# Graph network on one core: another queue for the clearing of the tables and another order of the loads in layer 0

## The diff under test

The four stores that clear `agg_table` are issued by ScalarE, ahead of its first work, in place of SyncE. `load_rest` is cut into eleven parts (LEAD = 11), and one part follows the source and window loads of each of the turns 0 to 10, which are written out; turns 11 to 24 stay a loop. The load of x is three loads of 8 blocks in place of one of 24, so VectorE waits for 64 in place of 32 on `s_x`. The weight loads are dealt out to turns 7 to 10.

```diff
-            sp.wait_ge(s_pool, 1)
-            for k in range(G):
-                sp.dma_start(agg_table[k].rearrange("(p r) f -> p (r f)", p=P), zeros).then_inc(s_clear[k], 16)
-            def load_rest():
-                sp.wait_ge(s_cols, 1)
-                sp.dma_start(rel_table..., rel_rows).then_inc(s_rel, 16)
-                for j, at in enumerate((0, 1, P, P + 1)):
-                    sp.dma_start(ends_i[:, j, :], ...).then_inc(s_edges, 16)
-                sp.wait_ge(s_rel, 16)
-                sp.wait_ge(s_colsv, 1)
-                for n, at in enumerate((1, 0, 2)):
...
-                sp.dma_start(xN[:, 0:FULLB, :], ...).then_inc(s_x, 16)
-                sp.wait_ge(s_pool, 2)
-                sp.dma_start(xN[0:TAILR, FULLB, :], a["x"][FULLB * P:N, :]).then_inc(s_x, 16)
-                for dst, src in weight_loads:
-                    sp.dma_start(dst, src).then_inc(s_wts, 16)
+            def load_rest(turn):
+                if turn == 0:
+                    sp.wait_ge(s_cols, 1)
+                    sp.dma_start(rel_table..., rel_rows).then_inc(s_rel, 16)
+                    for j, at in enumerate((0, 1, P, P + 1)):
+                        sp.dma_start(ends_i[:, j, :], ...).then_inc(s_edges, 16)
+                elif turn <= 3:
+                    if turn == 1:
+                        sp.wait_ge(s_rel, 16)
+                        sp.wait_ge(s_colsv, 1)
+                    n, at = turn - 1, (1, 0, 2)[turn - 1]
+                    for h in range(GHEADS):
+                        sp.dma_start(near_dst[h * ST:(h + 1) * ST, n], ...).then_inc(s_edges, 16)
+                elif turn <= 6:
+                    third = FULLB // 3
+                    b = third * (turn - 4)
+                    sp.dma_start(xN[:, b:b + third, :], ...).then_inc(s_x, 16)
+                    if turn == 6:
+                        sp.wait_ge(s_pool, 2)
+                        sp.dma_start(xN[0:TAILR, FULLB, :], a["x"][FULLB * P:N, :]).then_inc(s_x, 16)
+                else:
+                    for dst, src in weight_loads[turn - 7::LEAD - 7]:
+                        sp.dma_start(dst, src).then_inc(s_wts, 16)
...
-            turns(sp, fetch_sources, load_rest)
+            for i in range(LEAD):
+                for s in range(SLOTS):
+                    fetch_sources(i, s)
+                load_rest(i)
+            with sp.Fori(LEAD, TURNS - 1) as i:
+                for s in range(SLOTS):
+                    fetch_sources(i, s)
+            for s in range(SLOTS):
+                fetch_sources(TURNS - 1, s)
...
+            act.wait_ge(s_pool, 1)
+            for k in range(G):
+                act.dma_start(agg_table[k].rearrange("(p r) f -> p (r f)", p=P), zeros).then_inc(s_clear[k], 16)
             act.wait_ge(s_pool, 5)
             act.wait_ge(s_colsv, 2)
             copy_hotT(a_send, 0, 0)
...
-            dve.wait_ge(s_x, 32)
+            dve.wait_ge(s_x, 64)
```

More of the change, by code:

```diff
@@ L43 @@
 LAG = SPAN + 4
+LEAD = 11
 RING = 25
@@ L409, in _ @@
             sp.dma_start(first_i[0:1, :], a["dst"][1:1 + P * (TILES - 1) + 1:P].rearrange("(o t) -> o t", o=1)).then_inc(s_meta, 16)
-            sp.wait_ge(s_pool, 1)
-            for k in range(G):
-                sp.dma_start(agg_table[k].rearrange("(p r) f -> p (r f)", p=P), zeros).then_inc(s_clear[k], 16)
-            def load_rest():
-                sp.wait_ge(s_cols, 1)
-                sp.dma_start(rel_table.rearrange(by_rows, q=QUARTERS, r=ROWS), rel_rows).then_inc(s_rel, 16)
-                for j, at in enumerate((0, 1, P, P + 1)):
-                    sp.dma_start(ends_i[:, j, :],
-                                 a["dst"][at:at + P * (TILES - 1) + 1:P].rearrange("(o t) -> o t", o=1)).then_inc(s_edges, 16)
-                sp.wait_ge(s_rel, 16)
-                sp.wait_ge(s_colsv, 1)
-                for n, at in enumerate((1, 0, 2)):
+            def load_rest(turn):
+                if turn == 0:
+                    sp.wait_ge(s_cols, 1)
+                    sp.dma_start(rel_table.rearrange(by_rows, q=QUARTERS, r=ROWS), rel_rows).then_inc(s_rel, 16)
+                    for j, at in enumerate((0, 1, P, P + 1)):
+                        sp.dma_start(ends_i[:, j, :],
+                                     a["dst"][at:at + P * (TILES - 1) + 1:P].rearrange("(o t) -> o t", o=1)).then_inc(s_edges, 16)
+                elif turn <= 3:
[3 more added lines that the diff above has]
+                    n, at = turn - 1, (1, 0, 2)[turn - 1]
                     for h in range(GHEADS):
@@ L426, in load_rest @@
                                      a["dst"][at:at + EPAD].rearrange("(c j p) -> j c p", c=NSPAN, j=ST)).then_inc(s_edges, 16)
-                sp.dma_start(xN[:, 0:FULLB, :], a["x"][0:FULLB * P, :].rearrange("(b p) f -> p b f", p=P)).then_inc(s_x, 16)
-                sp.wait_ge(s_pool, 2)
-                sp.dma_start(xN[0:TAILR, FULLB, :], a["x"][FULLB * P:N, :]).then_inc(s_x, 16)
-                for dst, src in weight_loads:
-                    sp.dma_start(dst, src).then_inc(s_wts, 16)
+                elif turn <= 6:
+                    third = FULLB // 3
+                    b = third * (turn - 4)
+                    sp.dma_start(xN[:, b:b + third, :],
+                                 a["x"][b * P:(b + third) * P, :].rearrange("(b p) f -> p b f", p=P)).then_inc(s_x, 16)
+                    if turn == 6:
[4 more added lines that the diff above has]
+                        sp.dma_start(dst, src).then_inc(s_wts, 16)
             def fetch_idx(ns, i, s):
```

## The computation

```python
def _L0_gnn_ref(x, W, b, row, col, vals):        # row = src, col = dst, vals = edge_weight
    support = x @ W
    msgs = support[col] * vals[:, None]
    out = jax.ops.segment_sum(msgs, row, num_segments=N)
    return out + b

x = _layernorm(x + _L0_gnn_ref(x, L0_gnn_W, L0_gnn_b, src, dst, edge_weight), axis=-1)
# then: attention + feed-forward (layer 1), two GATv2 layers with pairnorm (2), attention (3)
```

## Baseline

| what | value |
|---|---|
| time, median of 3 runs | 3494.62 us (3493.48 to 3497.96) |
| the profiled execution: its time, its span | 3499.89 us, 3498.1 us |
| GpSimd, TensorE, VectorE, ScalarE busy | 67%, 66%, 54%, 48% of the span |
| granted TensorE clock, mean | 0.805 |
| chain that ended last, largest parts | GpSimd 25%, issue 12%, TensorE 7% of the span |
| DMA, mean over the span | 129 GB/s |
| DMA, 8 to 26 us: busy share, rate | 0.99, 382 GB/s |
| GpSimd busy, 36 to 60 us and 60 to 100 us | 18.28 us and 20.58 us |

### Profiler output for the unedited kernel

How to read it: one execution, slowest core, us unless ns; L and a number is a source line. 1 busy time by engine, 2 the same in 40 slices (tenths; PEclk the granted TensorE clock), 3 DMA queues, 4 the chain that set the end, 5 groups by cost and what they waited for, 6 DMA issues and landing times.

```text
span 3498.1 us, 59674 instructions
## 1 busy us (share of the span) xinstructions
PE 2320.5 (66%) x13758; PEld 2015.9 (58%) x13758; DVE 1884.9 (54%) x5521; ACT 1669.5 (48%) x3850; POOL 2356.4 (67%) x2132
## 2 busy tenths in 40 slices
PE   3666666664777777665677777567776756777776
PEld 3555555553566666653566666356666645666665
DVE  2222222222366666753467666346676665766676
ACT  2323232231455556542456665436666553665564
POOL 3888888885477777713777774277777606777773
PEclk8655555556899999977888887788898868999998
DMA  8666666664355555404666663366666405555552
GB/s 224 111 103 104 104 103 107 102 100 96 116 151 152 150 152 152 123 1 128 163 153 152 161 153 81 91 159 160 151 156 158 116 0 173 152 153 150 152 156 79
DMA packets 556699, 450.20 MB, mean 129 GB/s; under 512 B 106582, under 2 KB 475393, under 8 KB 556033
## 3 DMA queue, kind: packets, MB, share of 16 engines
q0 software_dynamic: 126464, 191.83, 27.0%
q1 hardware_dynamic: 430080, 256.66, 26.8%
HBM read 395.37 MB, written 52.38 MB: 128 GB/s over the span
## 4 chain that ended last, share of the span: by engine, by line
POOL 25%; issue 12%; PE 7%; DVE 5%; DMA 4%; ACT 1%; DVEq 0%; POOLq 0%; SPq 0%
POOL nodebuf L591 11%; POOL rowbuf L555 9%; POOL rowbuf L591 5%; DMA nodebuf<-xs_table,src_idx 2%; PE psA L1386 2%; PE psA L1390 2%; PE psQ L1398 1%; DVE nodebuf L1034 1%; DMA xd_table<-rowbuf 1%; DVE msg L1017 1%; PE psQ L1506 1%; DMA rowbuf<-kv_table,idx 1%; DMA rowbuf<-xs_table,src_idx 0%; DVE stats L1132 0%; ACT xN L739 0%
## 5 line engine op out<-in xcount | busy, mean ns | idle before, releaser
L555 POOL DMA_INDIRECT rowbuf<-kv_table,idx x832 | 826.8, 994 | 253.3 <-issue 249.6
L591 POOL DMA_INDIRECT nodebuf<-xs_table,src_idx x608 | 593.1, 975 | 372.2 <-DMA xd_table<-rowbuf 187.4
L568 POOL DMA_INDIRECT agg_table<-rowbuf,place x416 | 659.3, 1585 | 172.9 <-issue 139.5
L1308 PE MATMUL psQ<-winbuf,hotT 128*128 128x128 f32 x2496 | 424.9, 323 | 302.3 <-ACT hotT L655 248.5
L1308 PEld LDWEIGHTS psQ<-winbuf,hotT 128*128 128x128 f32 x2496 | 366.2, 225 | 384.5 <-issue 322.1
L655 ACT COPY hotT<-psT 128x512 f32<-128x512 f32 x312 | 182.9, 586 | 831.8 <-PE psT L1298 810.1
L639 ACT ACTIVATE hot<-iota,dst_rel 128x128 f32<-128x128 f32 x1664 | 526.3, 387 | 13.2 <-PE psQ L1398 12.9
L1326 PE MATMUL psA<-hot,msg 128*128 128x128 f32 x1664 | 355.4, 297 | 150.1 <-DVE msg L979 147.0
L926 DVE TENSOR_TENSOR nodebuf<-nodebuf,psA 128x256 f32 x832 | 349.2, 420 | 54.6 <-PE psA L1328 4.2
L1326 PEld LDWEIGHTS psA<-hot,msg 128*128 128x128 f32 x1664 | 263.6, 199 | 188.5 <-DVE nodebuf L926 142.7
L1386 PE MATMUL psA<-nodebuf,ident 128*128 128x260 f32 x608 | 220.3, 497 | 220.0 <-DMA nodebuf<-xs_table,src_idx 212.3
(11 more groups left out here) (226 smaller groups left out, 4098.7 us busy)
## 6 DMA issues: line engine op xcount, KB each, us to landing
winbuf<-xd_table SPq DMA_DIRECT2D x832, 65.0 KB
winbuf<-q_table SPq DMA_DIRECT2D x832, 64.0 KB
nodebuf<-in_src SPq DMA_DIRECT2D x104, 256.0 KB, 3.7
winbuf<-in_x SPq DMA_DIRECT2D x416, 64.0 KB
prod<-rel_table SPq DMA_DIRECT2D x104, 256.0 KB
score<-rel_table SPq DMA_DIRECT2D x104, 256.0 KB
rowbuf<-kv_table,idx POOLq DMA_INDIRECT x832
nodebuf<-xs_table,src_idx POOLq DMA_INDIRECT x608
```

The source lines that it names most:

```text
L555: pool.indirect_dma_start(out=rows[s][:, k * width:(k + 1) * width], out_offset=None, in_=table, in_offset=bass.IndirectOffsetOnAxis(ap=id ...
L568: pool.indirect_dma_start(out=agg_table[k], out_offset=bass.IndirectOffsetOnAxis(ap=place[s][:, k:k + 1], axis=0), in_=rows[s][:, k * D:(k ...
L591: pool.indirect_dma_start(out=slot[:, k, :], out_offset=None, in_=xs_table[n][:, :], in_offset=bass.IndirectOffsetOnAxis(ap=src_idx[:, G * ...
L1308: last = mm(psQ[par][:, k * D:(k + 1) * D], hotT[par][:, k, :], window[s][:, k, :], start=True, stop=True)
```

## Timing with the edit

The kernel needs nearly the same time, 0.31% less.

| | before | after |
|---|---|---|
| time, median of 20 runs each | 3494.27 us (3484.15 to 3505.31) | 3483.66 us (3471.96 to 3492.46) |
| ratio, 95% interval | | 0.9969 (0.996 to 0.9978): by the ratio 10.8 us less, 7.7 to 14.0 |
| the profiled execution: time, span | 3499.89, 3498.1 us | 3484.65, 3482.9 us |
| last scatter of layer 0 starts | 837.27 us | 822.09 us |
| from there to the end of the span | 2660.8 us | 2660.8 us |

The change made the kernel faster, by about half of the 21.8 us that were forecast; the time lies 0.7 us above the range. The two profiled executions differ by 15.2 us, and all of it lies ahead of the last scatter.

The account below looks back on a forecast made before the run. GpSimd's scatters were taken to set the pace of layer 0's scatter stage, and all after depends on its last scatter. Terms 16.8 + 5 = 21.8 us gave 3494.6 - 21.8 = 3472.8 us, range 3463 to 3483.

Parts of the forecast that it names:

- a hole in GpSimd's scatters: Layer 0's scatter stage: 17.14 us before the scatter at 75.45, as group 4's source load is issued only at 61.84.
- the second term: Start of layer 0's scatter stage: clearing on ScalarE's queue runs beside the sources, so the first scatter starts 5 us earlier.
- GpSimd sets the pace of the stage: Layer 0's scatter stage: 416 scatters of about 1.55 us, each with some 0.30 us of issue; four take 7.4 us.
- the hole would be closed: Layer 0: only five small loads stay ahead of group 4's sources after turn 0, so the 17.14 us hole goes.
- Which scatter the hole delays: Layer 0: scatters of groups 0 to 3 are through before group 4's sources are issued at 61.84.
- The reason had been named: Start of layer 0: clearing and sources share DMA engines; sources at about 15 give 10 us, waiting for most clearing almost nothing.
- The first term: Layer 0's scatter stage: closing the hole takes back 17.14 - 0.30 = 16.8 us.
- The way to the other side: Layer 0: spread loads lengthen scatter landings, 44 groups held up 0.7 us each, 31 us lost, 3503 us; chance of slower 0.04.

## Looking back

### Why the prediction was wrong

The change was forecast to gain 21.8 us: 16.8 from a hole in GpSimd's scatters that the spread loads would close, and 5 from an earlier first scatter. Measured were 10.8 us (7.7 to 14.0), and 15.4 us (9.8 to 21.0) in a second comparison. Between the first two profiled executions, one of each kernel, it was 15.2 us: of the 6.6 us that this falls short, 4.7 are missing in the second term, and 1.8 were given back later in the stage. The 4.4 us between 15.2 and 10.8 stay open.

**That GpSimd sets the pace of the stage** was right. Most of the 416 scatters still start 1.86 us after the one before, and from the thirteenth to the last they take 761 to 764 us in all eight traces, with the loads spread or not.

**That the hole would be closed** was right, and it is the main cause of the gain. SyncE issued the sources of group 4 behind the loads of x and of the weights, at 61.84 us; now it issues them at 30.54, behind five small transfers (four loads and a store) that took it 3.0 us. With the loads spread and the clearing left on SyncE the kernel took 3477.52 us against 3494.45 before (ratio 0.9948, 0.9936 to 0.996): the whole gain. With the clearing moved alone it took 3500.14 us (1.001, 0.9999 to 1.002): none.

**Which scatter the hole delays** (four scatters make a group, and groups count from 0) was read wrong. The forecast had the scatters of groups 0 to 3 through before group 4's sources were issued, but only twelve were: the hole stands ahead of group 3's first scatter, the thirteenth of all, because ScalarE copies a group's merged rows only behind the next group's scaling. The price of the hole did not hang on that.

**The second term, 5 us for an earlier first scatter, is the step that failed.** It was sized by the landing of the first sources, but the first scatter follows the windows of x (four loads of 64 KB), which are loaded behind them. The sources came 7.7 us earlier (17.62 in place of 25.30 us), the windows only 1.8 (24.32 in place of 26.15), and the first scatter 0.3 (35.14 in place of 35.40).

That 0.3 us is partly chance. In seven traces the clearing ran ahead of the first loads or beside them. In three of these TensorE's second spreading of windows, which stands between the first windows and the first scatter, took 1.13 us, and the first scatter followed the windows by 9.2 us; in four it took 2.05, and the first scatter followed by 10.8 to 11.3. Both occur with the clearing in either queue. Among the three the first scatter started at 32.98 us with the clearing in ScalarE's queue and at 34.74 and 35.40 with it in SyncE's; among the four at 35.14 and 35.43 against 36.83 and 36.87. Compared like with like, the term is worth 1.4 to 2.4 us and not 5. In the first two profiled executions TensorE happened to be slow after the change and not before it (2.05 and 1.85 us for the second spreading and the first merging, in place of 1.13 and 1.15), which took back 1.6 of the windows' 1.8 us. At the last scatter nothing of the term is seen: with the loads spread it starts at 822.09 and 821.32 us with the clearing in ScalarE's queue, and at 821.59 and 819.76 with it in SyncE's.

The reason had been named and priced too low: the clearing shares the DMA engines with the first loads. With the clearing put behind all loads of turn 0 (the first four groups) TensorE could take the first windows at 18.02 us. With the clearing beside them the engines moved 385 GB/s between 8 and 26 us, and 382 before the change, so no more bytes came through. In the first 35 us of the changed kernel ScalarE's queue has 576 packets for 6.82 MB (11.8 KB each), SyncE's 6831 for 3.11 MB (0.46 KB each). From 12 to 22 us the two queues moved almost the same number of packets, 316 and 311, but 3.78 and 0.32 MB: SyncE's small packets got through one for each large one. The Trainium skill, "DMA: Bandwidth & Descriptors", section "Issuing engines are not separate DMA queues", says that transfers started by different engines interleave on the same 16 DMA engines, and that a second issuer saves only the time to issue; this trace agrees as to the rate, with 385 against 382 GB/s. The same page of the Trainium skill, section "Queues, rings and completion order", says that a DMA engine takes turns between its queues packet by packet; this trace agrees, with 316 against 311 packets, though no run here varied the size of a packet.

Nor could a better order bring much. With the clearing put behind all loads of turn 0 the first scatter started at 29.30 us, but the fourth, whose table has to be cleared, then waited 3.78 us, and the last scatter came only 2.4 to 3.2 us earlier than in the changed kernel (3481.53 us, ratio 0.9965, 0.9952 to 0.9979: no further gain).

**The first term, 16.8 us, was one trace's number.** In the first two traces the thirteenth scatter came 17.0 us earlier, as forecast, and 1.8 us were given back by the last scatter, in longer scatters and one wait of 1.47 us for an earlier scatter. But the hole is what is left between the twelfth scatter, which follows the start, and the thirteenth, which followed SyncE: 17.14 us in the first trace of the kernel before, 13.30 in a second, 18.12 with the clearing moved alone. The last scatter, 837.27 and 835.04 us before, 822.09 and 821.32 after, puts the gain of layer 0 at 13 to 16 us.

**The way to the other side**, landings lengthened by the spread loads, was rightly held unlikely: 31 us were named, and at most 2.7 are seen. The landings' median was 3.5 to 3.7 us in four traces with the loads spread, and 3.4 and 4.1 in two without. From the thirteenth scatter to the last the changed kernel took 763.6 and 763.3 us, the kernel before 761.8 and 761.0; with the loads spread and the clearing on SyncE it took 761.4 and 762.5, so that difference is not clear of spread.

**What stays open.** Up to the last scatter the changed kernel is 13 to 16 us faster in the traces, its two timed comparisons give 10.8 and 15.4 us, and their intervals overlap with that. What lies behind the last scatter took 2651 to 2662 us in eight traces, and the two of the changed kernel alone differ by 4.1 us there; so 4 us between traces and times need no further cause, but none is excluded. The spreading of the loads came together with turns 0 to 10 written out and x loaded in three parts; no run took these apart, and it is the closed hole in the traces that ties the gain to the order of the loads.

### What to carry to other kernels

Count a hole together with what stands on both of its sides: here its end was pinned by another engine's queue and its start was not, so its length differed by 3.8 us between two traces of the same kernel, and an earlier start only lengthened it (18.12 us with the clearing moved alone). Loads that are not urgent belong behind the loads that feed the pacing engine, a few a turn. Another queue for the bulk traffic brought one load forward by 7.7 us here, but the last bytes that the first piece of work needs by 1.8 us only, as the DMA engines were full; ask which bytes must be through before the first piece of work, and count all of them.

### What the runs showed of the hardware

While the 6.8 MB of clearing were on their way, SyncE's issuing itself took longer, and in which queue the clearing stood made little difference. The four window loads of group 0 took SyncE 4.28 us to issue with the clearing ahead of them in its own queue (the kernel before), 4.31 us with it in ScalarE's queue (the changed kernel), and 1.93 us with the clearing issued behind them:

```profile
9.54 4.28 SPq L444 DMA_DIRECT2D winbuf<-in_x  x4
...
9.27 4.31 SPq L450 DMA_DIRECT2D winbuf<-in_x  x4
...
8.65 1.93 SPq L450 DMA_DIRECT2D winbuf<-in_x  x4
```

The longest case is four loads of 1.6 KB issued right behind the clearing in the same queue: they took 14.23 us. In the changed kernel the same four took 2.53 us, but there they were issued at 27.97 us, when the clearing had landed; in the kernel before, where the clearing had stood in the same queue, they took 2.53 us at 28.33:

```profile
27.97 2.53 SPq L417 DMA_DIRECT2D endbuf<-in_dst  x4
...
28.33 2.53 SPq L419 DMA_DIRECT2D endbuf<-in_dst  x4
```

What SyncE's issuing waits for is not shown. What stands behind such loads is late with them: group 4's sources were issued at 38.07 us in the kernel with the 14.23 us, and at 30.54 in the changed kernel.

TensorE's first matmuls after its pause took nearly twice their later time (2.05 and 1.13 us for the same eight), while the granted clock stood at 1.00 (2.4 GHz) from 16 to 36 us in the traces before and after. From 68 to 76 us in the kernel before, the same eight took 2.05 us at a granted clock of 0.50 (1.2 GHz). So the first matmuls took as long as at the lower level, and the clock as recorded does not account for it; no run here tried what does.
